# Extra TensorE multiplies ahead of the first modulation product and the first qkv product

### Which function is being tuned?

```python
ada = silu(cond) @ ada_w.T + ada_b
gamma1, gamma2, scale1, scale2, shift1, shift2 = split(ada, 6)
x1 = ln(x) * (scale1 + 1.0) + shift1
qkv = x1 @ mat_qkv_w.T + qkv_bias
...
x = x + attn_out * gamma1
x2 = ln(x) * (scale2 + 1.0) + shift2
h = gelu(x2 @ fc1_w.T + fc1_b)
x = x + (h @ fc2_w.T + fc2_b) * gamma2
# then the second layer: x + cond * (silu(ln(linear_attention(ln(x))) * (1 + scale) + shift) @ out_W + out_b)
```

### What does the change do?

The tile of ones is filled first among the constants, and two stages are put into TensorE's list: 44 multiplies of the ones with themselves (128x128, bf16) at place 0, and 40 more at place 4.5. Both write a part of the PSUM bank `ps_v`, which the qkv product of tile 0 writes anew before it is read. They wait for nothing but the first constant.

```diff
+WARM_FIRST, WARM_SECOND = 44, 40
...
         def constants(t):
+            pool.memset(m.ones[:], 1.0).then_inc(m.consts_made, 1)
             pool.memset(m.ident[:], 0.0).then_inc(m.consts_made, 1)
-            pool.wait_ge(m.consts_made, 1)
+            pool.wait_ge(m.consts_made, 2)
...
-            pool.memset(m.ones[:], 1.0).then_inc(m.consts_made, 1)
...
     def tensor(pe):
+        def keep_clock(n):
+
+
+            def stage(t):
+                pe.wait_ge(m.consts_made, 1)
+                for _ in range(n):
+                    pe.matmul(m.ps_v[:, 0:P], m.ones[:], m.ones[:], start=True, stop=True)
+            return stage
+
...
         return [
+            (keep_clock(WARM_FIRST), (0,)),
             (modulation(0, 0, ada1_here), (1,)),
+            (keep_clock(WARM_SECOND), (4.5,)),
             (carry_v_bias, (4,)),
```

### Where does the old version spend its time?

The page is one execution under the profiler, slowest core; times in us unless marked ns, Lnnn a source line. Parts: engine busy times, 40 slices in busy tenths (PEclk is TensorE's granted clock), DMA queues, the critical chain, the costliest instruction groups (busy, mean ns, idle before and its releaser), DMA issues.

```text
span 199.3 us, 4000 instructions; the slowest of 8 cores (193.8 to 199.3 us)
## 1 busy us (share of the span) xinstructions
PE 167.5 (84%) x1320; PEld 130.3 (65%) x1320; DVE 144.8 (73%) x376; ACT 98.7 (49%) x241; POOL 104.4 (52%) x148
## 2 busy tenths in 40 slices
PE   0437697598987699999899999899999989897953
PEld 0424285265865699899798878678787866675731
DVE  3579889959878663764868778885697489878860
ACT  5060583445784530849708552966575534433210
POOL 8307666873649660441634746563484372556561
PEclk9999999669999755899999999999999999999995
DMA  5989997497749756910002004100000000030311
GB/s 68 290 233 274 200 342 198 138 146 115 235 83 101 147 102 104 118 47 0 3 0 53 3 0 107 54 3 0 3 0 3 0 0 2 2 108 8 97 54 53
DMA packets 24691, 17.43 MB, mean 87 GB/s; under 512 B 14528, under 2 KB 22336, under 8 KB 24416
## 3 DMA queue, kind: packets, MB, share of 16 engines
q1 hardware_dynamic: 21808, 14.68, 34.2%
q10 hardware_dynamic: 2864, 2.51, 4.8%
HBM read 11.87 MB, written 1.08 MB: 65 GB/s over the span
## 4 chain that ended last, share of the span: by engine, by line
PE 50%; DVE 14%; DMA 11%; issue 8%; SPq 6%; ACT 5%; POOL 4%; POOLq 0%; DVEq 0%; ACTq 0%
DMA x_all<-in_x 9%; PE ps_qk L1387 8%; PE ps_o L981 7%; PE ps_s L1790 4%; PE ps_x L1753 4%; PE ps_qk L1371 3%; SPq L309 3%; PE ps_qkt L1371 3%; PE ps_qk L1017 3%; PE ps_s L1721 3%; DMA a_q_stack<-a_qk_t 2%; PE ps_s L995 2%; SPq L787 2%; PE ps_o L1802 2%; PE ps_o L512 2%
## 5 line engine op out<-in xcount | busy, mean ns | idle before, releaser
L1387 PE MATMUL ps_qk<-w_fc,f_h_split 128*128 128x256 bf16 x192 | 22.0, 273 | 0.0
L1387 PEld LDWEIGHTS ps_qk<-w_fc,f_h_split 128*128 128x128 bf16 x192 | 18.7, 98 | 2.2
L981 PE MATMUL ps_o<-a_v_pairs,a_e 128*128 128x66 f32 x128 | 18.9, 310 | 0.7 <-ACT a_e L919 0.7
L981 PEld LDWEIGHTS ps_o<-a_v_pairs,a_e 128*128 128x128 f32 x128 | 18.2, 227 | 1.3 <-ACT a_e L919 1.2
L1293 POOL TENSOR_TENSOR f_h_split<-f_h,f_h_split 128x256 bf16<-128x256 f32 x16 | 13.0, 822 | 9.5 <-DVE f_h_split L1446 9.5
L1017 PE MATMUL ps_qk<-w_qkv,a_x_split 128*128 128x512 bf16 x48 | 13.2, 416 | 3.6 <-POOL a_x_split L841 1.9
L847 POOL TENSOR_TENSOR x_all<-x_all,a_branch 128x256 f32<-128x256 f32 x8 | 6.9, 864 | 12.4 <-DVE a_branch L1089 12.4
L1371 PE MATMUL ps_qk<-f_x_split,w_fc 128*128 128x256 bf16 x96 | 11.8, 273 | 0.2 <-ACT f_h L1330 0.2
L1753 PE MATMUL ps_x<-l_v,l_k_t 64*128 64x128 f32 x64 | 11.3, 297 | 0.6 <-DVE l_kv L1883 0.5
L1790 PE MATMUL ps_s<-w_qvk,l_x_split 128*128 128x512 bf16 x48 | 11.7, 380 | 0.1
L1371 PE MATMUL ps_qkt<-f_x_split,w_fc 128*128 128x256 bf16 x96 | 11.8, 273 | 0.0
(11 more groups left out here) (178 smaller groups left out, 470.2 us busy)
## 6 DMA issues: line engine op xcount, KB each, us to landing
s_fc_full<-in_fc_w SPq DMA_DIRECT2D x2, 1024.0 KB, 11.3
s_w_ada<-in_ada_w SPq DMA_DIRECT2D x3, 512.0 KB, 13.6
a_k_stack<-a_qk_t SPq DMA_DIRECT2D x24, 64.0 KB, 3.8
a_q_stack<-a_qk_t SPq DMA_DIRECT2D x12, 128.0 KB, 3.9
a_v_pairs<-a_v SPq DMA_DIRECT2D x16, 66.0 KB, 3.6
a_gain<-gammas SPq DMA_DIRECT2D x8, 128.0 KB, 3.0
f_gain<-gammas SPq DMA_DIRECT2D x8, 128.0 KB, 3.1
l_gate<-in_cond ACTq DMA_DIRECT2D x16, 64.0 KB, 2.7
```

What stands on the lines that cost most here:

```text
L981: last = pe.matmul(o_blocks[:, s, 2 * k:2 * k + 2].rearrange("p r e -> p (r e)"), e[a][:, s, 2 * k:2 * k + 2].rearrange("p k q -> p (k q)" ...
L1387: last = pe.matmul(ps_y[:, i], h_split[a][:, hs, f, i * P:(i + 1) * P], m.w_fc2[:, ws, f], start=False, stop=(f == F_CHUNKS - 1 and k == 2))
```

### How fast was the old version?

| what | before |
|---|---|
| device time, median of 3 runs | 202.47 us |
| lowest and highest | 200.2, 202.77 us |
| the profiled execution's own time | 201.22 us |
| span of its slowest core, core 5 | 199.3 us |
| spans of the 8 cores | 193.8 to 199.3 us |
| PE, DVE, ACT, POOL busy on core 5 | 84%, 73%, 49%, 52% |

### Did it help?

The kernel now needs 0.78% more time.

With the change the kernel took 203.38 us (median of 20 executions, 201.44 to 205.27) against 201.48 us for the kernel before, timed beside it (20 executions, 200.2 to 203.16). The ratio is 1.0078, with a 95% interval of 1.0049 to 1.0107: slower by about 1.6 us (0.0078 x 201.48). Executions also come in a slower state (one die over 1% longer than the other, or the time over 1.5% above the fastest of the same kernel), and ratios here leave those out, so that a ratio need not be the quotient of the two medians given.

A forecast was written before the change was run, and what follows sets the result against it. The prediction took VectorE and the loads of x, not TensorE, to set the order in the first 25 us. It added 0 us for the first 44 multiplies and 0.1 us remaining to 202.47 us: 202.6 us, range 200.2 to 204.8 us.

The forecast's parts named there:

- the first 44 multiplies bring nothing: Before the first weights land: VectorE clears the key stack before reading the modulation product, so nothing starts earlier, 0 us.
- The faster product that was held possible: First modulation product, 7.56 to 11.13 us before: the first 44 multiplies may shorten it by half.
- The length of the second burst: The 40 multiplies between bias product and first qkv product: 2.7 us at full rate, 4.5 us at the slower rate.
- the length of the qkv product behind it: First qkv product: about 1.5 us instead of 1.70 us, or 2.72 us on core 0.
- How late VectorE comes: VectorE asks for the first qkv product at 21.56 us, finished at 22.4 to 24.1 us: 0.8 to 2.5 us late.
- VectorE and the loads of x, not TensorE, set the order at the start: First 25 us of the kernel: VectorE and the loads of x set the order, not TensorE.
- the cores whose qkv product had run slowly would lose least: First qkv product: cores where it ran slowly lose least from the delay; no separate size given.
- I take 0.1 us as what remains at the end: End of kernel: VectorE's wait for x at 25.41 us swallows 1.21 us of its lateness, leaving 0.1 us.
- The strongest way in which it might end faster: TensorE at full rate from the first burst: 40 multiplies under 2 us, later products gain about 1 us on slow cores, about 200.5 us.

The follow-up runs named there:

- 80 alone: The change with the first 44 multiplies left out and the second burst raised from 40 to 80 multiplies: ratio to the kernel before 1.0106, median 205.19 us.

### Why was the prediction right, and which term was too small?

The measured outcome is slower by 0.78% (interval 0.49 to 1.07%), 203.38 us, inside the forecast range of 200.2 to 204.8 us and within 2% as forecast. The main cause is the second burst: 40 multiplies stand in TensorE's list right ahead of the first qkv product, whose operands are ready before they end. The product was put off, and with it VectorE's work on it: counted from the start of the clearing of the key stack, the product began 7.59 us later before and 10.33 us later with the change, on the mean of the eight cores. With the 40 multiplies alone the kernel was slower by 1.32% (0.88 to 1.75%); with nearly as many (32) placed in a stretch in which TensorE idled anyway, and the first 44 kept, it was not measurably slower (ratio 1.0006, 0.9970 to 1.0042).

The forecast time itself was in part luck. It was 202.6 us, built as 0.1 us on top of 202.47 us, the median of three executions of the kernel before; twenty gave 201.48 us. So the forecast change of 0.1 us stands against 1.6 us by the ratio (1.9 us by the medians), and the starting point, 1 us too high, brought the forecast to within 0.8 us of the result.

- That the first 44 multiplies bring nothing was right: alone they gave a ratio of 1.0017 (0.9963 to 1.0071). The reason given, that VectorE clears the key stack before it reads the modulation product, held also where the product was faster: with these 44 alone it took 1.93 us on one core, and VectorE's first qkv addition came 10.36 us after the clearing began, as on the others. The faster product that was held possible came on few cores, however. With the change the burst ended at 5.2 to 6.1 us and the weights landed at 7.1 to 10.5 us; on core 4, where they came soonest, the product took 1.93 us, on two cores 3.26 and 3.41 us, and on five it still took 3.55 us or more.
- The length of the second burst was right: forecast 2.7 to 4.5 us, measured 2.84 to 4.23 us. So was the length of the qkv product behind it, forecast 1.5 us and measured 1.24 to 1.46 us.
- How late VectorE comes was right on six cores: forecast 0.8 to 2.5 us, measured 10.92 to 12.32 us from the start of the clearing to its first qkv addition, where it was 10.36 us on every core before, so 0.56 to 1.96 us, and 1.42 us on the mean. On two cores it was less than forecast (0.56 and 0.72 us).
- That VectorE and the loads of x, not TensorE, set the order at the start was right for some cores only. Before, the chain of waits of core 5 went over the loads of x, but that of core 0 went over the clearing, the split of the qkv weights and the qkv product. With the change, the burst stood in that chain on the slowest core.
- That the cores whose qkv product had run slowly would lose least was not borne out. The product of 2.72 us ended 10.31 us after the clearing began, just before VectorE wanted it, so its length had cost VectorE's first addition nothing. With the change this addition was later by 1.38 to 1.96 us on the four cores that had had the slow product, and by 0.56 to 1.56 us on the others.
- The step that failed in size is "I take 0.1 us as what remains at the end". It let a wait of VectorE for x, 1.21 us on core 5, swallow most of a delay forecast at 0.8 to 2.5 us; what was left by these numbers was anything up to 1.3 us, and 0.1 us is near the low end of that. Most cores have no such wait to give. In the profile of the kernel before three of the eight cores had such a wait (0.54, 0.92 and 1.21 us) and five had none, in two further executions of it three of sixteen cores had one (0.20, 0.20 and 1.45 us), and with the change no core had it. The addition for the second tile was still late by 1.31 us on the mean (16.98 against 15.67 us from the start of the clearing), and about 1.6 us arrived in the device time. The three cores with the wait were three of the five on which the clearing began before 11.4 us; on the three that began latest (11.98 us and after) there was none. The slowest core sets the time, and a core that starts late has its x already there. That this is why so little was swallowed is read from the traces and was not tried by itself.
- The strongest way in which it might end faster, that TensorE keeps its full rate from the first burst on, did not happen: the bias product ahead of the second burst took 1.91 to 1.92 us with and without the change, and the burst 2.84 us or more, not under 2 us.

On the rate, the Trainium skill ("TensorE: Matmul & The Clock Gate", "Part 1: The HAM clock gate (the "warmup" mystery)") says that TensorE's clock stands at 1.2 GHz by default and falls back to it when idle, and gives 106.7 ns as measured for a 128-column multiply there. This case agrees: the 40 multiplies took 4.23 us on core 1, or 0.106 us each, after TensorE had idled for 4.22 us and then done two short transposes and the bias product.

### What carries over to other kernels?

Extra work that is to raise TensorE's clock must end before the operands of the next real product are ready. Placed in a real gap it cost nothing that could be measured here. Placed in front of a ready product it costs about its length less the idle time that was there: the burst of 3.7 us on the mean of the cores put the product off by 2.74 us, and shortened it by 0.92 us on the mean (2.32 to 1.41 us). First ask whether a reader waits for the product that is to become faster: here neither the modulation product nor the bias product had one. For the qkv product there was little to win: before the change, on the two cores where it took 2.72 us and VectorE did not wait for x, VectorE's second qkv addition came 15.70 and 15.98 us after the clearing began, against 15.36 us on the cores with neither a product of 2.72 us nor such a wait. And slack that one core shows in one execution must not be subtracted from a delay, since a core without it may be the one that sets the time.

### What was not expected of the hardware?

The granted clock of the profile does not show the low rate at the start. Windows of PE on core 1, the kernel before (start and end of the window, its length, PE busy with its count, granted clock, DMA share, GB/s):

```profile
10.00:15.00 5.00, 1.95 (x9) 1.00 1.00 213
15.00:20.00 5.00, 3.52 (x9) 1.00 0.83 232
```

The same with the change:

```profile
10.00:15.00 5.00, 3.22 (x15) 0.50 1.04 305
15.00:20.00 5.00, 2.56 (x10) 0.50 0.99 354
```

The bias product lies in the second window of both and took 1.91 us in both, which is near twice the 1.03 us that it took behind a burst. So TensorE ran at the same low rate, 1.2 GHz of its two levels, under a granted clock of 1.00 before and of 0.50 with the change. The record goes with the first burst: in the profiled executions without it (the kernel before, 40 alone, 80 alone) it stood at 1.00 on every core up to 25 us, and with the 40 alone the mean clock was 0.935 to 0.968. At least a part of the lower mean clock with the change (0.901 to 0.957 against 0.934 to 0.975) is therefore no slower TensorE, but the low rate showing in the record after an early burst. The Trainium skill ("TensorE: Matmul & The Clock Gate"), under "Seeing it yourself", warns that the clock gate's events in a trace can be unreliable; durations of the same product are the better witness here.

The landing of the first loads differed by up to 3.7 us between the cores of one execution of an unchanged kernel (clearing from 10.57 to 14.28 us), which is over twice the effect measured here.
